# Asking for the experts' weights at an even pace over 44 experts instead of as soon as there is room

## The chip, the cores and the metric

The kernel runs on one core of a Trainium2 chip: TensorE (matrix products into PSUM), VectorE, ScalarE (activation functions), GpSimd and SyncE, each with its own instruction stream, and 16 DMA engines that move data between HBM and SBUF. The engines run apart from each other and meet through counting semaphores. The metric is the device time of one execution in microseconds.

## The reference

A gated cross attention followed by a mixture of experts, in float32, over 4 x 1024 tokens of width 256. The part that matters here is the second one. Each of 48 experts chooses its own 128 tokens (`cap`) by the router's logits:

```python
cap = int(CAP_FACTOR * T / E)                       # 128
logits = xf @ Wr.T
vals, idx = jax.lax.top_k(logits.T, cap)
w = jax.nn.softmax(vals, axis=-1)
xg = xf[idx]
h = jax.nn.gelu(jnp.einsum('ecd,esdm->ecsm', xg, W1) + b1[:, None], approximate=False)
y = jnp.einsum('ecsm,esmk->ecsk', h, W2) + b2[:, None]
y = y.reshape(E, cap, D) * w[..., None]
out = jnp.zeros_like(xf).at[idx.reshape(-1)].add(y.reshape(-1, D))
```

An expert has S = 4 slices; W1 of a slice is 256 x 256, W2 is 256 x 64. The expert's result is added into the rows of its tokens, and a token may belong to several experts.

## The kernel before, in words

First comes the attention over 32 tiles of 128 tokens, then the routing, then a loop over the 48 experts (E), which the change concerns. It starts about 390 us into the span. Every engine runs its own loop over e:

- TensorE, per expert: turn the gathered tokens (`turn_tokens`, L1158), the first layer in two halves (`hidden`, L1172), the second layer (`output`, L1185), and the turn back of the result (`turn_back`, L1196). In its order the halves of expert e stand around the second layer of expert e - 1.
- ScalarE: eight Gelus per expert (NM = 8), four after each half of `hidden` (L966). Each adds one to the semaphore `h_act`, which is thus a count of Gelus from 0 to 384.
- VectorE: `biased` (L833, adds the bias to the second layer's result), `turned` (L824, copies the turned tokens), `weigh` (L841, multiplies by the routing weight into one of two buffers `yo`).
- GpSimd: the gathers of an expert's row numbers and routing weights (`meta`, L442) and of its tokens (L451), some experts ahead, and the scatter (L460), an indirect DMA that adds the 128 weighted rows to the output in HBM. Since a token may occur in two experts, a scatter is issued only when the one before has landed (L459).
- SyncE: the weights. There are W = 12 buffers; experts 0 to 11 are loaded ahead of the loop. An expert's weights are five pieces of 256 KB: four slices of W1 (`load_w1`, L291) and W2 (`load_w2`, L295). Expert e goes into the buffer of expert e - 12. A slice of W1 is asked for once the Gelus that follow from the old slice are done, which is a count of `h_act`; W2 once the second layer of expert e - 12 is done (`y2_ps`). The pieces for experts 12 to 47 are 36 x 5 = 180.

TensorE's `hidden` waits for all five pieces of its expert. All DMAs, from whichever queue (SyncE's is called q1 in the profile, GpSimd's q0), run on the same 16 DMA engines.

Of the kernel before, what the change touches and what calls it, by code (L numbers as in the profile page):

```python
# [32 lines left out]
E, S, M, KO = 48, 4, 256, 64  # L33
# [23 lines left out]
W = 12  # L57
# [4 lines left out]
NM = S * 2  # L62
# [36 lines left out]
def chunk(i):  # L99

    a = CH * i
    n = min(CH, FLAT - a)
    return a, n, a // NK, (a + n - 1) // NK - a // NK + 1


def there(k, lag):
# [27 lines left out]
def build(nc, x, ctx_in, mask, g_xattn, g_ffn, Wq, Wk, Wv, Wo, Wr, W1, b1, W2, b2, out):  # L134
# [3 lines left out]
    with ExitStack() as ctx:  # L138
# [10 lines left out]
        s = {n: ctx.enter_context(nc.semaphore(n)) for n in names}  # L149
# [106 lines left out]
        free = kblk[0:LP].rearrange("p a f -> p (a f)")  # L256
# [17 lines left out]
        def block_ps(i):  # L274

            _, n, _, nh = chunk(i)
            to = score_ps[0:n, i, :] if i < 4 else bank[3][0:n, :]
            return to[:, 0:KC * B * DV * nh].rearrange("p (c b w) -> p c b w", c=KC, b=B)
# [3 lines left out]
        @block.sync  # L282
        def _(sp):
            def load_x(b, u):
                sp.dma_start(xpairs[:, 4 * b:4 * b + 4, u, :],
                             x[b, u * HALF:(u + 1) * HALF, :].rearrange("(j p) d -> p j d", p=P)
                             ).then_inc(x_in[2 * b + u], 16)

            def load_w1(e, *slices):
                for sl in slices or range(S):  # L290
                    sp.dma_start(w1[e % W][:, sl], W1[e][sl].rearrange("(p c) m -> p c m", c=KC)  # L291
                                 ).then_inc(w_in[e % W], 16)

            def load_w2(e):
                sp.dma_start(w2[e % W], W2[e].rearrange("s (p c) k -> p s c k", c=2)).then_inc(w_in[e % W], 16)  # L295

            def store_normed(b, j, u):

                sp.wait_ge(s["x2_ready"], 8 * b + 2 * j + u + 1)
                sp.dma_start(normed[one((8 * b + j + 4 * u) * P, P)], x2[:, u, :]).then_inc(x2_stored[u], 16)  # L300

            for dst, src, sem in ((wk, Wk, "wk_in"), (None, None, "ctx_in"), (wv, Wv, "wv_in"), (wq, Wq, "wts_in"),
                                  (wo, Wo, "wts_in")):
                if dst is None:
                    sp.dma_start(ctx_sb, ctx_in.rearrange("b k d -> k b d")).then_inc(s[sem], 16)
                else:
                    sp.dma_start(dst, src.rearrange("(k p) n -> p k n", p=P)).then_inc(s[sem], 16)
            load_x(0, 0)
            for i in range(1, 2 * B):
                load_x(i // 2, i % 2)  # L310
            for e in range(KEPT):
                load_w1(e)
                load_w2(e)
            with sp.Fori(0, B) as b:
                with sp.Fori(0, 4) as j:
                    store_normed(b, j, 0)
                    store_normed(b, j, 1)

                for u in range(2):
                    sp.dma_start(out[one(b, 1)][0][u * HALF:(u + 1) * HALF].rearrange("(j p) d -> p j d", p=P),  # L320
                                 xpairs[:, one(4 * b, 4), u, :]).then_inc(s["out_stored"], 16)

            sp.wait_ge(s["lg_ps"], NT)
            for e in range(KEPT + OVER_X, W):
                load_w1(e)
                load_w2(e)
            sp.wait_ge(s["out_stored"], 16 * 2 * B)
            for e in range(KEPT, KEPT + OVER_X):
                load_w1(e)
                load_w2(e)  # L330
            for e in range(W, E):

                for sl in range(S):
                    sp.wait_ge(s["h_act"], NM * (e - W) + 2 * sl + 2)
                    load_w1(e, sl)
                sp.wait_ge(s["y2_ps"], e - W + 1)
                load_w2(e)
            sp.wait_ge(s["out_stored"], 16 * 2 * B)

        @block.gpsimd  # L340
        def _(pool):
# [41 lines left out]
            def rstd(n, i, ln, ready, mid, done):  # L383

                _, mv, var, to = ln
                pool.wait_ge(s[ready], apart(pool, s, n + 1))
                pool.tensor_scalar(var[:, i, :], mv[:, i, 1:2], EPS, None, ALU.add).then_inc(s[mid], 1)  # L387
                pool.wait_ge(s[mid], 2 * n + 1)
                pool.tensor_tensor(to[:, i, 0:1], var[:, i, :], minus_half[:], ALU.pow).then_inc(s[mid], 1)  # L389
                pool.wait_ge(s[mid], apart(pool, s, 2 * n + 2))  # L390
                pool.tensor_scalar(to[:, i, 1:2], mv[:, i, 0:1], to[:, i, 0:1], -1.0, ALU.mult, ALU.mult
                                   ).then_inc(s[done], 1)
# [90 lines left out]
        def _(dve):  # L483
# [54 lines left out]
            def prepare_rest():  # L538
                for n, i in enumerate(CHUNKS):
                    if n in (0, 3):  # L540
                        dve.wait_ge(s["p_prep"], 6 if n else 5)
                    _, rows, _, nh = chunk(i)
                    link(dve.tensor_copy(vblk[0:rows].rearrange("p b (c i) w -> p c b i w", c=KC)
                                         [:, :, :, i, 0:nh * DV], block_ps(i)), True)
                assert prep[0] == V_BLOCKS
                dve.wait_ge(s["p_prep"], 7)
                link(dve.tensor_copy(wrT[:], bank[0][:, 0:KC * E].rearrange("p (c e) -> p c e", c=KC)))
                link(dve.tensor_copy(b2T[:], bank[0][:, KC * E:2 * KC * E].rearrange("p (c e) -> p c e", c=KC)))
                link(dve.tensor_copy(b1T[:].rearrange("p n c -> p c n"),
                                     bank[1][:, 0:2 * E * S].rearrange("p (c n) -> p c n", c=2)))  # L550
                assert prep[0] == V_PARAMS
                dve.wait_ge(s["a_prep"], A_GATE)
# [419 lines left out]
        def _(pe):  # L972
# [29 lines left out]
            for i in CHUNKS:  # L1002
                a, n, h0, nh = chunk(i)
                if i == CHUNKS[3]:
                    pe.wait_ge(s["v_prep"], V_KEYS)
                    pe.wait_ge(s["a_prep"], A_KEYS)
                for h in range(nh):

                    at = CH - (NK * (h0 + h) - a)
                    mm = pe.matmul(block_ps(i)[:, :, :, h * DV:(h + 1) * DV], shifted[:, at:at + n],  # L1010
                                   vheads[:, :, :, h0 + h, :], start=True, stop=True)
                if i in (CHUNKS[2], CHUNKS[-1]):
                    mm.then_inc(s["p_prep"], 1)
# [221 lines left out]
```

## Time and profile before

| what | us |
|---|---|
| median of three runs (676.87 to 682.07) | 679.0 |
| the profiled execution, its own time | 684.21 |
| its span, first to last instruction | 682.4 |
| TensorE busy | 577.8 |
| VectorE busy | 391.3 |
| ScalarE busy | 303.4 |
| GpSimd busy | 259.9 |

The span is what the profile divides into lines and stretches; the execution's own time lies 1.8 us above it. Issuing a DMA is not counted as busy time. A DMA's landing time runs from its issue to the semaphore that tells of its end. Scatters are counted from 0 to 47 in the order of their rows, as the experts are.

### The profile page before, as it was taken

The numbers are of one execution on the slowest core, as the hardware profiler recorded it, in microseconds if no ns is written. First come the engines' busy times: TensorE is split into PE (matmuls) and PEld (weight loads), VectorE is DVE, ScalarE is ACT, GpSimd is POOL, SyncE is SP. The second block draws the span as 40 slices with busy tenths as digits, with TensorE's granted clock in tenths as the row PEclk, the third lists the DMA queues.
The fourth block names the chain that finished last, engine by engine and source line by source line (L and its number), as shares of the span: only waits on it lengthen the run. The fifth ranks groups of instructions, "written<-read, shape, count | busy, mean of one in ns | idle before, by whom it ended". The sixth has DMA issues, their size and how long they took to land. (4 is left out here: it accounts for less than half of the span.)

```text
span 682.4 us, 14911 instructions
## 1 busy us (share of the span) xinstructions
PE 577.8 (85%) x4510; PEld 503.4 (74%) x4510; DVE 391.3 (57%) x1284; ACT 303.4 (44%) x879; POOL 259.9 (38%) x440
## 2 busy tenths in 40 slices
PE   5789999999999999996100499999999898899992
PEld 3568888888888888884000499998888787799991
DVE  2747679999999999999999022222212212222221
ACT  0246666666666666662002044443333333334440
POOL 3255631111111111111210665565555556467531
PEclk9779999999999999996555599999999999999996
DMA  8990000200020002000741199999999899873322
GB/s 237 359 358 21 17 17 16 78 17 15 15 77 15 16 11 77 15 22 16 241 137 38 46 270 295 273 290 253 256 258 270 215 280 249 232 186 57 57 28 23
DMA packets 79704, 91.35 MB, mean 134 GB/s; under 512 B 8453, under 2 KB 53158, under 8 KB 79654
## 3 DMA queue, kind: packets, MB, share of 16 engines
q1 hardware_dynamic: 67455, 76.88, 34.2%
q0 software_dynamic: 10752, 12.64, 11.9%
q10 hardware_dynamic: 1447, 1.18, 0.8%
q8 instruction: 29, 0.48, 0.3%
q14 instruction: 21, 0.17, 0.1%
HBM read 75.21 MB, written 15.47 MB: 133 GB/s over the span
## 5 line engine op out<-in xcount | busy, mean ns | idle before, releaser
L966 ACT ACTIVATE probT<-score_ps,b1T 128x128 f32<-128x128 f32 x384 | 109.5, 368 | 186.0 <-PE score_ps L1172 186.0
L1172 PE MATMUL score_ps<-xT,w 128*128 128x128 f32 x1024 | 134.5, 286 | 0.5 <-DVE xT L824 0.5
L1172 PEld LDWEIGHTS score_ps<-xT,w 128*128 128x128 f32 x1024 | 128.1, 200 | 2.6 <-DVE xT L824 0.9
L841 DVE TENSOR_SCALAR x<-bank,meta 128x256 f32<-128x256 f32 x48 | 23.2, 483 | 169.9 <-DMA out_dram<-x,meta 147.0
L460 POOL DMA_INDIRECT out_dram<-x,meta x48 | 77.5, 1616 | 97.7 <-DVE x L841 73.4
L1061 PE MATMUL score_ps<-kblk,qT 128*128 (+3 forms) x256 | 80.0, 452 | 2.6 <-DVE prob L631 1.3
L387 POOL TENSOR_SCALAR ln_var<-ln_mv 128x1 f32<-128x1 f32 x64 | 14.1, 220 | 176.0 <-DVE ln_mv L682 146.7
L1107 PE MATMUL score_ps<-proj,probT 124*128 (+4 forms) x640 | 74.3, 273 | 0.0
L1107 PEld LDWEIGHTS score_ps<-proj,probT 124*128 124x128 f32 (+1 forms) x640 | 74.0, 192 | 0.1
L1061 PEld LDWEIGHTS score_ps<-kblk,qT 128*128 128x128 f32 x256 | 44.7, 197 | 26.6 <-issue 18.9
L442 POOL DMA_INDIRECT meta<-table,slot_of x48 | 47.3, 986 | 32.5 <-DMA table<-prob 18.1
L833 DVE TENSOR_SCALAR o_sb<-bank,b2T 128x128 f32<-128x128 f32 x96 | 29.0, 343 | 46.1 <-PE bank L1185 46.1
L571 DVE MAX8 m<-work 112x8 f32<-112x256 f32 x128 | 53.7, 419 | 1.9 <-DVE work L558 1.4
L592 DVE FIND_INDEX8 i<-m,work 112x8 uint32<-112x256 f32 x128 | 53.5, 418 | 0.0
L1172 PE MATMUL score_ps<-xT,xall 128*128 128x128 f32 x384 | 49.8, 283 | 0.0
L581 DVE MATCH_REPLACE8 work<-m,work 112x256 f32<-112x256 f32 x120 | 49.0, 408 | 0.0
L890 ACT ACTIVATE probT<-bank 124x512 f32<-124x512 f32 (+1 forms) x96 | 46.8, 523 | 4.7 <-PE bank L1042 3.0
L1172 PEld LDWEIGHTS score_ps<-xT,xall 128*128 128x128 f32 x384 | 47.2, 197 | 0.8
L1042 PE MATMUL bank<-ident,prob 128*124 128x128 f32 (+1 forms) x320 | 45.6, 273 | 0.7 <-ACT probT L890 0.5
L883 ACT ACTIVATE xT<-bank 128x256 f32<-128x256 f32 x32 | 12.3, 385 | 65.0 <-PE bank L1027 65.0
L1149 PE MATMUL bank<-both,kblk 112*128 112x48 f32 x2 | 0.7, 430 | 45.8 <-DVE kblk L815 45.8
L389 POOL TENSOR_TENSOR ln_rstd<-ln_var,minus_half 128x1 f32<-128x1 f32 x64 | 36.6, 571 | 5.3
(180 smaller groups left out, 981.9 us busy)
## 6 DMA issues: line engine op xcount, KB each, us to landing
w<-in_L_ffn_W_dram SPq DMA_DIRECT2D x160, 256.0 KB, 4.2
xall<-in_L_ffn_W_dram SPq DMA_DIRECT2D x60, 256.0 KB, 4.2
proj<-in_L_ffn_W_dram SPq DMA_DIRECT2D x20, 256.0 KB, 4.0
xall<-in_x_dram SPq DMA_DIRECT2D x8, 512.0 KB, 10.3
normed<-x SPq DMA_DIRECT2D x32, 128.0 KB, 1.7
out_dram<-xall SPq DMA_DIRECT2D x8, 512.0 KB, 3.4
table<-prob ACTq DMA_DIRECT2D x2, 384.0 KB, 4.9
meta<-table,slot_of POOLq DMA_INDIRECT x48, 3.9
```

The costliest lines, as they stand in the source:

```text
L389: pool.tensor_tensor(to[:, i, 0:1], var[:, i, :], minus_half[:], ALU.pow).then_inc(s[mid], 1)
L442: pool.indirect_dma_start(meta[:, e, :], None, table, bass.IndirectOffsetOnAxis(ap=slot_of[:, e:e + 1], axis=0)).then_inc(meta_in[e % W], 16)
L460: pool.indirect_dma_start(out_rows, bass.IndirectOffsetOnAxis(ap=meta[:, e, 0:1].bitcast(U32), axis=0), yo[:, e % 2, :], None, compute_op= ...
L571: dve.max(m8[:, v, rr, :], work[:, r % 3, :]).then_inc(s["eight"], 1)
L581: dve.match_replace(work[:, (r + 1) % 3, :], m8[:, v, rr, :], work[:, r % 3, :], TAKEN).then_inc(s["taken"], 1)
L592: dve.max_index(i8[:, v, rr, :], m8[:, v, rr, :], work[:, r % 3, :]).then_inc(s["places"], 1)
L890: act.activation(probT[0:CH, v, q0:q1, :], bank[g % 2][0:CH, 0:P * (q1 - q0)] .rearrange("p (q t) -> p q t", t=P), ACT.Copy).then_inc(s["p ...
L966: act.activation(hT[:, e % 2, m, :], h_psum[e % 2][:, m, :], ACT.Gelu, bias=b1T[:].rearrange("p n c -> p (n c)")[:, NM * e + m:NM * e + m + 1]
L1042: mm = pe.transpose(bank[g % 2][0:n, (q - q0) * P:(q - q0 + 1) * P], prob[:, v, a:a + n], ident[:])
L1061: mm = pe.matmul(score_ps[:, q, (h0 - first) * NK:(h1 - first) * NK], qT[:, v, c, :], kblk[:, one(t // 8 * KC + c, 1), (h0 - c * HH) * NK: ...
L1107: mm = pe.matmul(pv_psum[:, h0 * DV:(h0 + nh) * DV], probT[0:n, v, q, :], vblk[0:n, one(t // 8, 1), q, 0:nh * DV], start=(q == 0), stop=(q ...
L1172: mm = pe.matmul(h_psum[e % 2][:, m, :], w1[e % W][:, sl, k, c::2], xgT[:, e % 2, k, :], start=(k == 0), stop=(k == KC - 1))
```

## The change

SyncE's wait ahead of each of the 180 pieces becomes a wait for a Gelu count out of a new function, `paced`. It is the larger of two counts: the one at which the place is free (`free`, as before), and 8 plus an even step, 8 x 44 / 180 = 1.956 Gelus per piece. W2 gets such a wait too, ahead of its old one. The order of the pieces, their sizes and what every other engine does are the same.

```diff
+def paced(e, piece):
+
+    free = NM * (e - W) + 2 * min(piece, S - 1) + 2
+    return max(free, NM + (NM * (E - W + 8) * ((S + 1) * (e - W) + piece)) // ((S + 1) * (E - W)))
...
                 for sl in range(S):
-                    sp.wait_ge(s["h_act"], NM * (e - W) + 2 * sl + 2)
+                    sp.wait_ge(s["h_act"], paced(e, sl))
                     load_w1(e, sl)
+                sp.wait_ge(s["h_act"], paced(e, S))
                 sp.wait_ge(s["y2_ps"], e - W + 1)
                 load_w2(e)
```

The counts, worked out from these lines, for the four slices of W1 and for W2 (before, W2 waited for the second layer of expert e - 12 instead of a count):

| expert | before | after |
|---|---|---|
| 12 | 2, 4, 6, 8, - | 8, 9, 11, 13, 15 |
| 30 | 146, 148, 150, 152, - | 184, 185, 187, 189, 191 |
| 47 | 282, 284, 286, 288, - | 350, 352, 354, 356, 358 |

## Rows read from the trace of the kernel before

**Rows 1.** The page's chain that ended last, by line, with shares of the span.
```profile
DMA out_dram<-x,meta 26%; PE score_ps L1172 9%; PE bank L1185 2%; DVE x L841 2%; PE bank L1158 1%; DMA table<-prob 1%; DVE kblk L131 1%; PE bank L1196 1%; POOL meta L442 0%; DMA xn<-normed,meta 0%; POOL out_dram L460 0%; ACT prob L952 0%; DVE counts L767 0%; DVE counts L768 0%; DVE kblk L765 0%
```

**Rows 2.** Timeline, GpSimd's scatters 0, 10, 33, 34, 44, 46, 47: start, us, what.
```profile
398.91 1.64 POOL L460 DMA_INDIRECT out_dram<-x,meta  x1 [0.94 <-DVE x L841]
...
462.86 1.62 POOL L460 DMA_INDIRECT out_dram<-x,meta  x1 [1.87 <-DVE x L841]
...
607.42 1.62 POOL L460 DMA_INDIRECT out_dram<-x,meta  x1 [1.44 <-DVE x L841]
612.15 1.62 POOL L460 DMA_INDIRECT out_dram<-x,meta  x1 [0.57 <-DVE x L841]
...
659.08 1.55 POOL L460 DMA_INDIRECT out_dram<-x,meta  x1 [3.00 <-DMA out_dram<-x,meta]
...
669.05 1.55 POOL L460 DMA_INDIRECT out_dram<-x,meta  x1 [3.76 <-DVE x L841]
673.63 1.55 POOL L460 DMA_INDIRECT out_dram<-x,meta  x1 [3.03 <-DMA out_dram<-x,meta]
```

**Rows 3.** The chain of waits in order of time: start, us, what.
```profile
411.27 5.79 DMA out_dram<-x,meta
...
417.11 0.76 issue
417.87 5.92 DMA out_dram<-x,meta
```

**Rows 4.** The scatters by tile, stretch 398 to 607, then 612 to 660.
```profile
L460 POOL DMA_INDIRECT out_dram<-x,meta x33: 1619/1625/1639, 398.9 to 601.8; - x33
...
DMA to landing us min/median/max: 4.3/5.5/6.7
...
L460 POOL DMA_INDIRECT out_dram<-x,meta x11: 1552/1619/1633, 612.1 to 659.1; - x11
...
DMA to landing us min/median/max: 3.7/3.9/4.7
```

**Rows 5.** Timeline, TensorE's second layer, the first two and last two experts.
```profile
394.47 1.09 PE L1185 MATMUL bank<-probT,w 128*64 128x128 f32 x16
399.92 1.09 PE L1185 MATMUL bank<-probT,w 128*64 128x128 f32 x16
...
664.67 1.09 PE L1185 MATMUL bank<-probT,xall 128*64 128x128 f32 x16
669.17 1.09 PE L1185 MATMUL bank<-probT,proj 128*64 128x128 f32 x16 [1.10 <-ACT probT L966]
```

**Rows 6.** Timeline, SyncE's queue, early in the loop, and its last piece.
```profile
401.06 0.38 SPq L295 DMA_DIRECT2D w<-in_L_ffn_W_dram  x1
401.48 3.40 SPq L291 DMA_DIRECT2D w<-in_L_ffn_W_dram  x4
...
605.69 0.38 SPq L295 DMA_DIRECT2D proj<-in_L_ffn_W_dram  x1
```

**Rows 7.** DMA queues, packets, MB, share of 16 engines: 398 to 460, then 460 to 600.
```profile
q1 hardware_dynamic: 12707, 15.06, 73.5%
q0 software_dynamic: 2160, 2.57, 23.5%
...
q1 hardware_dynamic: 24589, 29.39, 63.4%
q0 software_dynamic: 4904, 5.77, 27.5%
```

**Rows 8.** The weights' pieces by tile w, stretch 386 to 620: issue ns, landing.
```profile
L291 SPq DMA_DIRECT2D w<-in_L_ffn_W_dram x96: 327/382/1584, 390.5 to 577.4; - x96
...
DMA to landing us min/median/max: 2.9/3.9/5.3
```

**Rows 9.** Timeline, ScalarE's Gelus of one expert.
```profile
400.03 1.14 ACT L966 ACTIVATE probT<-score_ps,b1T 128x128 f32<-128x128 f32 x4 [0.96 <-PE score_ps L1172]
403.38 1.14 ACT L966 ACTIVATE probT<-score_ps,b1T 128x128 f32<-128x128 f32 x4 [2.21 <-PE score_ps L1172]
```

## The prediction

> **What bounds the kernel now.** Start with the chain of waits. It puts 26% of the span on one transfer, the scatter that adds an expert's weighted rows to the output [rows 1]. So the next view is GpSimd's timeline of that line, L460 [rows 2]. Scatter 0 is issued at 398.91, scatter 33 at 607.42: 208.5 us for 33 scatters, 6.32 us each. From 612.15 (scatter 34) to 659.08 (scatter 44) it is 46.9 us for ten, 4.7 us each. What is between two scatters stands in the chain in order of time [rows 3]: the transfer itself (5.79 us), then 0.76 us until the next one is issued, because L459 lets a scatter go only when the one before has landed. So a period is the landing time plus about 0.8 us.
>
> The landing time is what differs between the two stretches [rows 4]: a median of 5.5 us (4.3 to 6.7) for scatters 0 to 32, a median of 3.9 us (3.7 to 4.7) for the eleven from 612.15 on. What ends between them is the stream of weights: SyncE asks for its last piece at 605.69 [rows 6].
>
> TensorE is the other bound. The products of L1185 close each expert. They start 5.45 us apart where nothing stalls them (394.47, 399.92) [rows 5], so 46 periods from the first, at 394.47, would take 250.7 us; the 47th starts at 664.67, 270.2 us later. TensorE therefore waits 19.5 us in all. It gets ahead of the scatters while it can, is then held by them (L840 lets VectorE weigh an expert only when the scatter of two experts before has landed, and the bias copy and TensorE's turn back queue behind that on VectorE), and runs free again once the weights are in. In that free part the scatters catch up by 5.45 - 4.7 = 0.75 us per expert, and they have just caught up at the end: scatter 46 leaves at 669.05, right behind TensorE's last full expert, and scatter 47 at 673.63 [rows 2, 5]. Both chains end together now. A gain has to come out of the loaded scatters, and at most 19.5 us of it counts.
>
> **The change part by part.** No instruction is added on an engine except one wait for the Gelu count ahead of each second-layer piece, on SyncE, which has nothing else queued but the wait at its very end: nothing. The order of pieces stays. The bytes stay.
>
> *When pieces are asked for.* Before, five pieces per expert follow as soon as their quarter is free: the second-layer piece at 401.06, then four of the first layer from 401.48 within 3.40 us [rows 6]. Afterwards piece i is asked for at Gelu 8 + 1.956 i: 4.09 pieces per expert, two or three in each run of four Gelus. An expert has two such runs of 1.14 us, 3.35 us apart here (400.03, 403.38) [rows 9]. So the rate falls to 82%, and the longest cluster from three pieces or more to about two.
>
> *Are weights late?* The last piece is asked for at Gelu 358, in the second half of expert 44 (8 Gelus an expert, counted from 0). Expert 47's first product stands two experts behind that on TensorE, 2 x 5.45 = 10.9 us. Pieces land 2.9 to 5.3 us after their issue [rows 8]. So some 5 us of cover are left and I cost this at nothing. Earlier experts have more cover, since the pace gains on use. Were the cover gone, each late piece would cost its lateness once, at the end, a few us at most.
>
> *How many scatters run beside weights.* Before, 33. The last piece is asked for at 605.69, when TensorE has just finished expert 35 and scatter 32 is in the air: scatters run about two and a half experts behind. Afterwards the last piece goes out in expert 44, so scatters 0 to 42 are loaded: 43. The rest, four periods, cost 4.7 us each. So the last scatter is issued at 398.9 + 43 P + 4 x 4.7 = 417.7 + 43 P, where P is the loaded period; today it is 673.6. The change breaks even at P = 5.95 (a landing of 5.15 us).
>
> *The loaded period.* This is the term that the trace before does not show; its bounds are these. From above, 6.32 us, the period of today, since nothing makes a piece dearer. From below, 5.45 us: below that TensorE is the bound and a faster scatter is hidden. To choose between them I take the DMA share of the two queues [rows 7]. From 398 to 460, TensorE at its free pace, the weights' queue (q1) takes 73.5% of the 16 engines and the gathers and scatters (q0) 23.5%: 97% together. In an expert's 5.45 us that is 4.01 us for five pieces, 0.80 each, and 1.28 us for the rest. At 4.09 pieces it is 3.27 + 1.28 = 4.55 us: 84% at TensorE's pace, 80% at a period of 5.7. From 97% to about 82% a queue in front of a transfer should shrink by more than in proportion. For a queue speaks the spread of landings: 2.4 us between the extremes under weights (4.3 to 6.7), 1.0 us without (3.7 to 4.7) [rows 4]; a fixed toll would not widen it. Against it speaks the stretch from 460 to 600: q1 at 63.4% and q0 at 27.5%, 91%, and the scatters are hardly quicker there: 6.40 us a period over the ten from 398.91 to 462.86, 6.29 over the 23 from there to 607.42 [rows 2]. So I do not take full relief. I take a landing of 4.9 us, between the lowest loaded one (4.3) and today's median (5.5), P = 5.7.
>
> *The sum.* 417.7 + 43 x 5.7 = 662.8, against 673.6 for the last scatter's issue: 10.8 us less. What lies behind it (landing and the kernel's end, to 682.4) stays. The profiled execution had 684.2 us, the median of the three runs is 679.0; I take the difference off the median: 668 us.
>
> **The rivals.**
> *TensorE becomes the bound.* If landings fall to 4.65 us or less, P is 5.45 and the whole 19.5 us go: 679 - 19.5 = 659.5. For it: 84% leaves room, and clusters are shorter. Against it: the 91% stretch gave nothing.
> *The delay goes with the bytes.* Every piece may cost the scatters the same wherever it falls. Today's surplus is 33 x (6.32 - 4.7) = 53.5 us; spread over more scatters it is still 53.5 us, and 398.9 + 47 x 4.7 + 53.5 = 673.3: no change, 679. For it: at 91% and at 97% the scatter costs alike. Against it: the spread.
> *A toll for company: slower.* If a scatter pays for weights being under way at all, and not for how many, ten more scatters pay it. At today's 6.32 us the sum is 417.7 + 271.8 = 689.5, 16 us more: 695; at a toll reduced by a tenth of the surplus (P = 6.16), 682.6, 9 us more: 688. It decides from P = 5.95 on. For it: the equal landings of the two stretches. Against it: even today landings of 4.3 us occur beside weights.
> On this the Trainium skill has a rule (DMA: Bandwidth & Descriptors, section Queues, rings and completion order): each DMA engine takes turns between the queue rows that have work, a packet at a time. By that rule a scatter would pay for the presence of weights' packets, not for the length of the line behind them, which is this rival; its time would be 688 to 695. The median loaded landing of 5.5 us agrees with it, the spread from 4.3 to 6.7 us does not.
> *The pace does nothing.* Were the Gelu count reached only after the old conditions anyway, the asks would not move. It can't be: for expert 30 the thresholds are 184 to 191 in place of 146 to 152, four experts later.
>
> **How the numbers follow.** Partial relief (P from 5.5 to 5.8, 7 to 17 us less): 0.36. TensorE as the bound: 0.18. Bytes, within 6.8 us either way (P from 5.8 to 6.11): 0.29. Toll: 0.17. One per cent is 6.8 us, about what a measurement here can tell from no change; the first two are faster by more than that, 0.54, the third is the same, 0.29, the last slower, 0.17. The likeliest is 668; its own range is 662 to 672. Faster than 659 is not to be had while TensorE's pace stays; at the other end P = 6.11 gives 686. Range 659 to 686.
>
> **What would show it.** In the changed kernel's trace SyncE's last piece should leave in expert 44, some 45 to 50 us later than 605.69. GpSimd's L460 should have a period near 5.7 us up to scatter 42 or so, and landings with a median near 4.9. The DMA share from 460 to 600 should be near 80 to 85%. L1185 should wait clearly less than 19.5 us in all. A weight wait at L1172 in the last experts would show the cover gone. A loaded median of 5.2 us or more makes the forecast wrong; a median below 4.7, with L1185 at 5.45 throughout, makes it too careful.

## The result, and the profile after

The changed kernel takes 675.1 us against 679.1 us, medians of 20 runs each; the ratio is 0.992 (95% interval 0.9894 to 0.9947), some 5.4 us less. The medians are of all runs and lie 4.0 us apart; the ratio, like every ratio below, leaves out the few executions that were in a slower state (the profile that the forecast was made from is of one), and no loop is given for the run with five at once, whose only profile is of such an execution. The change makes the kernel faster, but by less than one per cent and by half of the 11 us that were forecast.

The page of the kernel after, its span and its chain by line, answers to [rows 1]:

```profile
span 668.1 us, 14947 instructions
...
DMA out_dram<-x,meta 31%; DVE x L848 2%; PE score_ps L1179 1%; POOL meta L449 1%; DMA table<-prob 1%; DVE kblk L137 1%; DMA xn<-normed,meta 0%; POOL out_dram L467 0%; POOL xn L458 0%; PE bank L1165 0%; DVE counts L774 0%; ACT prob L959 0%; DVE counts L775 0%; PE bank L1192 0%; POOL x2T L458 0%
```

The scatter has a larger share of the chain than before (31% against 26%), and TensorE's first layer, which had 9%, has 1%. (Lines after the new function are up by 6 or 7: L460 is L467, L1185 is L1192, L295 is L301.)

GpSimd's timeline, scatters 0, 41, 42, 46 and 47, for [rows 2]:

```profile
394.43 1.64 POOL L467 DMA_INDIRECT out_dram<-x,meta  x1 [0.35 <-DVE x L848]
...
630.93 1.58 POOL L467 DMA_INDIRECT out_dram<-x,meta  x1 [2.58 <-DVE x L848]
636.02 1.57 POOL L467 DMA_INDIRECT out_dram<-x,meta  x1 [3.51 <-DVE x L848]
...
654.78 1.55 POOL L467 DMA_INDIRECT out_dram<-x,meta  x1 [3.63 <-DVE x L848]
659.36 1.55 POOL L467 DMA_INDIRECT out_dram<-x,meta  x1 [3.03 <-DMA out_dram<-x,meta]
```

SyncE's last piece, for [rows 6], and TensorE's second layer, first and 47th expert, for [rows 5]:

```profile
632.34 0.38 SPq L301 DMA_DIRECT2D proj<-in_L_ffn_W_dram  x1
```

```profile
389.99 1.09 PE L1192 MATMUL bank<-probT,w 128*64 128x128 f32 x16
...
644.59 1.09 PE L1192 MATMUL bank<-probT,xall 128*64 128x128 f32 x16
```

42 scatters are loaded, at (636.02 - 394.43) / 42 = 5.75 us; the last five periods take 4.67 us each. From scatter 0 to scatter 47 it is 264.9 us, 9.8 us less than the 274.7 us before. TensorE's 46 periods take 254.6 us; it waits 3.9 us instead of 19.5. It is done early now: scatter 46 leaves 10.2 us after the 47th expert's second layer began, before it was 4.4 us. So the scatters alone set the end now, as the forecast's sum had it.

This profile is of one execution, though, and 4.5 us of its shorter span lie ahead of scatter 0 (394.4 against 398.9), which the change cannot touch: in a second profile of the kernel before it is 394.2. That profile and a second one of the changed kernel stand below; there the stretch from scatter 0 to scatter 47 shrinks by 5.3 us.

The DMA queues from 460 to 600, for [rows 7]:

```profile
q1 hardware_dynamic: 22461, 26.81, 61.5%
q0 software_dynamic: 5459, 6.40, 25.1%
```

### The profile page after: what moved, and what is told of

It is laid out like the page before. It is cut to its first block and busy times, and to the rows that moved or that the text cites. A ratio compares the mean times of both kernels' runs of the same rounds, so it can differ in the third digit from the quotient of the medians.

```text
span 668.1 us, 14947 instructions
## 1 busy us (share of the span) xinstructions
PE 570.1 (85%) x4510; PEld 501.7 (75%) x4510; DVE 392.1 (59%) x1284; ACT 303.5 (45%) x879; POOL 260.0 (39%) x440
## 5 line engine op out<-in xcount | busy, mean ns | idle before, releaser
L1179 PE MATMUL score_ps<-xT,w 128*128 128x128 f32 x1024 | 133.1, 284 | 0.5 <-DVE xT L831 0.5
L467 POOL DMA_INDIRECT out_dram<-x,meta x48 | 77.5, 1616 | 87.3 <-DVE x L848 52.8
L1068 PE MATMUL score_ps<-kblk,qT 128*128 (+3 forms) x256 | 78.3, 444 | 1.9 <-DVE prob L638 1.3
L396 POOL TENSOR_TENSOR ln_rstd<-ln_var,minus_half 128x1 f32<-128x1 f32 x64 | 36.6, 571 | 5.3
```

The source lines that it names most:

```text
L467: pool.indirect_dma_start(out_rows, bass.IndirectOffsetOnAxis(ap=meta[:, e, 0:1].bitcast(U32), axis=0), yo[:, e % 2, :], None, compute_op= ...
L1068: mm = pe.matmul(score_ps[:, q, (h0 - first) * NK:(h1 - first) * NK], qT[:, v, c, :], kblk[:, one(t // 8 * KC + c, 1), (h0 - c * HH) * NK: ...
L1179: mm = pe.matmul(h_psum[e % 2][:, m, :], w1[e % W][:, sl, k, c::2], xgT[:, e % 2, k, :], start=(k == 0), stop=(k == KC - 1))
```

## The experiments

The question was why the loaded scatters got quicker: because fewer pieces come per scatter (the rate), because fewer come at once (the cluster), because each piece costs a scatter the same wherever it falls (the bytes), or for another reason. "Loop" is the time from the issue of scatter 0 to that of scatter 47 in a run's profile, "loaded" the number of scatters up to the last piece and their mean period.

| run | ratio to before (95%) | loop, us | loaded |
|---|---|---|---|
| before, first and second profile | 1 | 274.7, 272.6 | 33 at 6.32, 33 at 6.24 |
| change, first profile | 0.992 (0.9894 to 0.9947) | 264.9 | 42 at 5.75 |
| change, second profile | 0.9909 (0.9875 to 0.9942) | 267.3 | 42 at 5.81 |
| even steps over 36 experts | 0.9917 (0.9889 to 0.9945) | 266.5 | 34 at 6.05 |
| five at once, over 44 | 1.0169 (1.0118 to 1.0219) | - | - |
| no pieces | 0.975 (0.9701 to 0.9799) | 255.1 | 0 |
| beat behind scatter and gather, 4.4 pieces | 0.9875 (0.9836 to 0.9914) | 263.8 | 41 at 5.75 |
| the same, 5 pieces | 0.995 (0.9917 to 0.9984) | 268.3 | 36 at 5.98 |
| beat ahead of the scatter, 4.4 pieces | 1.0525 (1.048 to 1.057) | 306.7 | 41 at 6.80 |
| beat right behind the scatter, 4.4 pieces | 0.9746 (0.9688 to 0.9804) | 255.1 | 41 at 5.51 |
| the same, 5 pieces | 0.978 (0.9725 to 0.9835) | 260.7 | 36 at 5.81 |
| even over 36, two Gelus later | 0.9994 (0.9956 to 1.0032) | 270.0 | 34 at 6.15 |
| the change, two Gelus later | 0.9811 (0.9766 to 0.9855) | 260.0 | 42 at 5.64 |

**Both kernels once more.** No edit.

> The kernel before once more, unchanged, for a second profile. The first one had 274.7 us between the issues of scatter 0 and scatter 47 and a loaded period of 6.32 us. If that execution was an ordinary one, this one has 273 to 276 us there. If the forecast went wrong because that profile showed the scatters slower than they mostly are, this one has some 268 to 271 us (period 6.15 to 6.2) and the stretch ahead of the loop differs as well.

> The changed kernel, unchanged, for a second profile. Its first one had 264.9 us between scatters 0 and 47, a loaded period of 5.75 us, but also 4.5 us less ahead of the loop than the profile of before, which the change cannot touch. If the gain of an ordinary execution is half of what that profile shows, this one has 268 to 271 us and a loaded period of 5.83 to 5.90; if it is all there, 264 to 266. Time against before: 0.990 to 0.995.

Scatters 0, 33 and 47 of the kernel before, from GpSimd's timeline of the second profile:

```profile
394.16 1.64 POOL L460 DMA_INDIRECT out_dram<-x,meta  x1 [1.03 <-DVE x L841]
...
600.15 1.62 POOL L460 DMA_INDIRECT out_dram<-x,meta  x1 [0.82 <-DVE x L841]
...
666.72 1.55 POOL L460 DMA_INDIRECT out_dram<-x,meta  x1 [2.95 <-DMA out_dram<-x,meta]
```

And of the changed kernel's second profile scatters 0, 42 and 47, then the landings of its scatters from 393 to 600 (by tile):

```profile
395.91 1.64 POOL L467 DMA_INDIRECT out_dram<-x,meta  x1 [0.80 <-DVE x L848]
...
640.05 1.57 POOL L467 DMA_INDIRECT out_dram<-x,meta  x1 [4.18 <-DVE x L848]
...
663.24 1.55 POOL L467 DMA_INDIRECT out_dram<-x,meta  x1 [2.92 <-DMA out_dram<-x,meta]
```

```profile
DMA to landing us min/median/max: 3.9/5.0/6.4
```

Each came out between its two expectations. The loop of the profile that the forecast was made from is 2 us longer than the second one's (274.7 against 272.6), and the changed kernel's first is 2 us shorter than its second. 272.6 to 267.3 is 5.3 us, what the ratio gives. TensorE's 46 periods take 268.1 us in the second profile of before and 256.8 us in that of the change, so there it waits 17.4 and 6.1 us.

**The rate or the cluster.** The first run keeps the old rate with even steps, the second keeps the new rate and asks for five pieces at once.

```diff
-    return max(free, NM + (NM * (E - W + 8) * ((S + 1) * (e - W) + piece)) // ((S + 1) * (E - W)))
+    return max(free, NM + (NM * (E - W) * ((S + 1) * (e - W) + piece)) // ((S + 1) * (E - W)))
```

> The pieces at even steps, but over 36 experts: 1.6 Gelus a piece, five pieces an expert as before, the last one asked for near expert 36. Only the clusters are taken apart, the rate is that of before. If the clusters make the landings long, the loaded period falls from 6.32 to some 5.9 and the time by 8 to 12 us (ratio 0.984 to 0.988). If the rate does it, or if the delay goes with the bytes, the period and the time stay within 3 us of before (0.996 to 1.004).

```diff
-    free = NM * (e - W) + 2 * min(piece, S - 1) + 2
+    free = NM * (e - W) + NM
...
-                    sp.wait_ge(s["h_act"], paced(e, sl))
+                    sp.wait_ge(s["h_act"], paced(e, 0))
                     load_w1(e, sl)
-                sp.wait_ge(s["h_act"], paced(e, S))
```

> The rate of the change (4.09 pieces per expert over 44 experts), but the five pieces of an expert asked for at one moment, every 9.78 Gelus. Only the rate falls, the clusters are as long as they can be. If the clusters matter, landings under a cluster stay at 5.5 us or more, and with 43 loaded scatters the time is 5 to 14 us above before (1.007 to 1.02). If the rate matters alone, the time is that of the changed kernel (0.990 to 0.995). If the delay goes with the bytes, it is that of before.

The first missed both its marks and still says most: at the old rate the gain is that of the change (0.9917 against 0.992), so the 44 experts are not what brings it. The DMA engines are as full from 460 to 600 as in the kernel before, q1 and q0 together 92% against 91% [rows 7]:

```profile
q1 hardware_dynamic: 26150, 30.82, 66.5%
q0 software_dynamic: 5383, 6.34, 25.5%
```

Nor did the lower rate help in the second: it loses 1.7%, within the range named for clusters. Between the change and the even steps over 36 the surplus is the same, 42 x (5.75 - 4.67) = 45 us and 34 x (6.05 - 4.68) = 47 us, as if by bytes; against before, 33 x (6.24 - 4.75) = 49 us, it is not much less. But five at once, with the same bytes, lose where the change gains, so what a piece costs is not fixed, and the rate alone does not set it.

**The floor.** The 180 pieces are left out, and TensorE's wait for weights goes by the first load of a buffer; experts 12 to 47 compute with old weights, so the output is not the reference's.

```diff
-            for e in range(W, E):
...
-                    load_w1(e, sl)
...
-                load_w2(e)
...
-                    pe.wait_ge(w_in[e % W], WLOADS * (e // W + 1))
+                    pe.wait_ge(w_in[e % W], WLOADS)
```

> The kernel before without the 180 pieces: experts 12 to 47 use the weights that lie in the buffers, so the output is not the reference's; all else is the same. This gives the floor. If the scatters' landings beside weights are all that holds TensorE, the landings stay at 3.8 to 3.9 us, TensorE never stalls in the loop, and the loop takes 254 to 256 us between scatters 0 and 47, 18 to 19.5 us less than before (ratio 0.971 to 0.975). If something else holds it, the time stays above that.

Landings by tile over the whole loop, then TensorE's second layer, first and 47th expert:

```profile
DMA to landing us min/median/max: 3.7/3.9/5.1
```

```profile
391.73 1.09 PE L1178 MATMUL bank<-probT,w 128*64 128x128 f32 x16
...
642.31 1.09 PE L1178 MATMUL bank<-probT,xall 128*64 128x128 f32 x16
```

250.6 us for 46 periods, 5.45 each: nothing but the weights' packets held the loop, and 2.5% is all there is.

**The place against the scatter.** The pieces now follow the scatters, 4.4 to one, by a beat of GpSimd: a one-element write that adds one to a new semaphore `go`, for which SyncE waits. Three kernels differ in nothing but the beat's place among GpSimd's instructions: behind the scatter and the next gather of `meta`, right behind the scatter, or ahead of it.

```diff
+def turn_of(e, piece):
+    return max(e - W, (10 * ((S + 1) * (e - W) + piece)) // 44) + 1
...
-                    sp.wait_ge(s["h_act"], NM * (e - W) + 2 * sl + 2)
+                    sp.wait_ge(s["go"], turn_of(e, sl))
                     load_w1(e, sl)
+                sp.wait_ge(s["go"], turn_of(e, S))
                 sp.wait_ge(s["y2_ps"], e - W + 1)
...
                 scatter(e)
+                pool.memset(beat[:, e:e + 1], 0.0).then_inc(s["go"], 1)
                 if e + META < E:
                     gather_meta(e + META)
```

(shown: right behind the scatter)

> The pieces tied to the scatters instead of to the Gelus, 4.4 per scatter: GpSimd gives a beat on a semaphore of its own (a one-element write) behind each scatter and the gather that follows it, some 3 us after the scatter's issue, and SyncE asks then. The weights' packets then fall behind the scatter's rows and ahead of the next one's. If it is the place of the weights against the scatter that makes the landing long, landings fall to 4.0 to 4.6 us, TensorE is the bound, and the time is 13 to 19 us below before (0.972 to 0.981). If the delay goes with bytes or clusters alone, it is no better than the change (0.990 or above, as all pieces come in clusters of four or five).

> The same tie, 4.4 pieces per scatter, but with the beat given just ahead of each scatter's issue, so that the weights' packets meet the scatter's. Same rate, same clusters as with the beat behind. If the place matters, landings are 5.8 to 6.8 us for the 41 scatters up to the last piece, and the time is 10 to 30 us above before (1.015 to 1.045). If only rate and cluster matter, it takes as long as the kernel with the beat behind the scatter, within 3 us.

With the same pieces at the same number per scatter, in the same clusters, the beat ahead takes 1.0525 and the beat behind the gather 0.9875: 44 us by the place alone. The beat ahead overshot its range. It is not the beat itself that costs: its unloaded periods are 4.65 us, as elsewhere. Landings with the beat ahead, 393 to 600:

```profile
DMA to landing us min/median/max: 4.7/6.0/7.0
```

When a scatter's packets move by themselves shows in the DMA view of one unloaded scatter, that issued at 643.14 in the second profile of before (40 slices of 0.1 us from 643.1; digits are tenths of the engines' time):

```profile
DMA  0000000000000000000008955998998530000000
```

Its packets move from 2.1 to 3.3 us after the issue. With the beat ahead, scatter 16 (issued at 503.20) has none of its packets in that stretch, but weights (DMA view, 505.3 to 506.5), and both queues move in the next 2.1 us (506.5 to 508.6); with the beat right behind the scatter, whose run follows below, scatter 17 (issued at 492.61) has the stretch almost to itself (494.7 to 495.9):

```profile
q1 hardware_dynamic: 162, 0.22, 81.0%
...
q0 software_dynamic: 191, 0.22, 54.2%
q1 hardware_dynamic: 498, 0.32, 51.8%
```

```profile
q0 software_dynamic: 112, 0.11, 96.4%
q1 hardware_dynamic: 11, 0.02, 7.1%
```

So the packets of a scatter among weights can start over a microsecond late, and then move beside theirs. As a sign of the weights that it meets, take their share just before its packets are due, from 1.0 to 2.5 us after the issue (in so short a stretch the view can give more than 100%). That share (q1, DMA view of the stretch for one scatter) in the second profile of before, scatter 16, then with the beat ahead, scatter 16:

```profile
q1 hardware_dynamic: 314, 0.48, 99.3%
```

```profile
q1 hardware_dynamic: 279, 0.51, 94.1%
```

Over scatters 15 to 20 it is 81 to 104% before (second profile), 94 to 114% with the beat ahead, 27 to 92% in the changed kernel's second profile and 4 to 88% with the beat right behind. Six scatters are few, though: the even steps over 36 experts two Gelus later, a run below that gains nothing, have 24 to 90%. In the changed kernel scatters 16 and 20, with the issues around them:

```profile
q1 hardware_dynamic: 333, 0.33, 92.4%
...
q1 hardware_dynamic: 62, 0.11, 26.8%
```

```profile
489.76 1.63 POOL L467 DMA_INDIRECT out_dram<-x,meta  x1 [1.82 <-DVE x L848]
496.41 1.62 POOL L467 DMA_INDIRECT out_dram<-x,meta  x1 [2.47 <-DVE x L848]
...
514.22 1.63 POOL L467 DMA_INDIRECT out_dram<-x,meta  x1 [1.28 <-DVE x L848]
519.85 1.62 POOL L467 DMA_INDIRECT out_dram<-x,meta  x1 [1.45 <-DVE x L848]
```

With 92.4% ahead of it a scatter lands in 5.8 us and its period is 6.65 us, with 26.8% it is 4.8 and 5.63 us. These are the two ends. In between, a single scatter follows its share loosely: scatter 18, with 72.2%, has a period of 6.37 us, and over the 42 loaded scatters of this profile share and landing have a correlation of only 0.23.

**An earlier beat, and the rate again.** The beat behind the gather had missed its mark (0.972 to 0.981). With 5 pieces per scatter in place of 4.4 (`// 50` for `// 44`) it lost 5 us more:

> The beat behind each scatter, with five pieces per scatter instead of 4.4, so that all are asked for over 36 scatters. The cluster is 2.1 us of issues in place of 1.8 us, and its end comes nearer to the next scatter's rows. If the place alone matters, landings are up to 0.3 us longer than with 4.4 pieces while pieces come, for fewer scatters, and the time is within 3 us of that kernel. If the rate mattered, it would be 5 us or more slower than that kernel.

So its pieces seem still to reach the next scatter, and the longer cluster the more (the share just ahead, over all loaded scatters, is 60% with 4.4 pieces and 81% with 5). The beat was moved 1.3 us ahead, as in the diff above, and run with 4.4 and with 5 pieces:

> The beat behind the scatter's issue and ahead of the gather that follows it, so 1.3 us earlier than in the run with the beat behind both; 4.4 pieces per scatter. There the weights' packets still filled a good half of the time in which the next scatter's rows were to start. If the place decides, that overlap goes, landings have a median of 4.1 to 4.5 us, the period is held by TensorE at 5.45 to 5.5, and the time is 15 to 19 us below before (0.972 to 0.978). If the place had done what it can, it stays at 0.985 to 0.990.

> The same earlier beat, five pieces per scatter, all asked for over 36 scatters: the rate of before. If the place decides and the rate does not, the time is within 3 us of the same beat with 4.4 pieces. If a higher rate costs something of its own, it is 4 us or more above that.

Scatters 0, 41 and 47 with 4.4 pieces, then TensorE's second layer, first and 47th expert:

```profile
396.94 1.64 POOL L467 DMA_INDIRECT out_dram<-x,meta  x1 [0.97 <-DVE x L849]
...
622.95 1.58 POOL L467 DMA_INDIRECT out_dram<-x,meta  x1 [2.29 <-DMA out_dram<-x,meta]
...
652.04 1.56 POOL L467 DMA_INDIRECT out_dram<-x,meta  x1 [2.91 <-DMA out_dram<-x,meta]
```

```profile
392.49 1.09 PE L1193 MATMUL bank<-probT,w 128*64 128x128 f32 x16
...
643.15 1.09 PE L1193 MATMUL bank<-probT,xall 128*64 128x128 f32 x16
```

0.9746 is the floor's ratio with all pieces loaded: TensorE's 46 periods take 250.7 us. It beats both kernels. The DMA engines are no emptier for it: from 460 to 600 they are at 94%, where the kernel before had 91% [rows 7]:

```profile
q1 hardware_dynamic: 24657, 29.50, 64.7%
q0 software_dynamic: 5691, 6.76, 29.1%
```

With 5 pieces the ratio is 0.978, some 2 us more, and the intervals overlap; but the loop of its one profile is 5.6 us longer (260.7 against 255.1). So with a good place the rate of before still gains most of the 2.5%, and whether five pieces per scatter cost something of their own is open.

**Is it the even steps or the place they get?** The same steps, two Gelus later, over 36 experts (`E - W` for `E - W + 8`) and over 44.

```diff
-    return max(free, NM + (NM * (E - W + 8) * ((S + 1) * (e - W) + piece)) // ((S + 1) * (E - W)))
+    return max(free, NM + 2 + (NM * (E - W + 8) * ((S + 1) * (e - W) + piece)) // ((S + 1) * (E - W)))
```

> The even steps over 36 experts, all two Gelus later (10 + 1.6 i in place of 8 + 1.6 i). Rate and step are those of the run over 36 experts; only the place against the Gelus moves, and with it the place against the scatters, by about half a run of Gelus. If even steps as such make the gain, the time stays within 3 us of that run (0.988 to 0.996). If the gain came from the place that the pieces happened to get, it moves by 4 us or more, either way.

> The change itself, all asks two Gelus later (10 + 1.956 i). With a step of nearly two Gelus each run of four gets two pieces whether or not they are shifted, so the place against the scatters hardly moves. If the place decides, the time is within 3 us of the changed kernel (0.988 to 0.996), unlike the steps of 1.6, where the same shift took the whole gain. If two Gelus of delay cost something in themselves, it loses 4 us or more (0.997 and above).

Over 36 the shift takes the whole gain (0.9994 against 0.9917). Over 44 it doubles it (0.9811 against 0.992), which I had not expected: that two pieces fall into each run of Gelus does not pin the place. So neither even steps as such nor the rate make the gain. What is left is the place that the pieces happen to take against the scatters. For these kernels, whose pieces go by Gelus, that is argued and not set by hand; for it speaks the weights' share from 1.0 to 2.5 us after the issue, as a mean over all loaded scatters of each profile (the DMA view of each, as above):

| run | mean share, % | loaded period, us |
|---|---|---|
| beat ahead of the scatter, 4.4 pieces | 99 | 6.80 |
| before, first and second profile | 95, 94 | 6.32, 6.24 |
| even over 36, two Gelus later | 84 | 6.15 |
| beat behind scatter and gather, 5 pieces | 81 | 5.98 |
| even steps over 36 experts | 72 | 6.05 |
| the change, two Gelus later | 71 | 5.64 |
| change, first and second profile | 61, 61 | 5.75, 5.81 |
| beat behind scatter and gather, 4.4 pieces | 60 | 5.75 |
| beat right behind the scatter, 5 pieces | 56 | 5.81 |
| beat right behind the scatter, 4.4 pieces | 50 | 5.51 |

The period falls with the share on the whole. The change two Gelus later does not fit: its share is higher than the change's and its period shorter. So this share is not all of the place, and why that shift doubles the gain stays open.

## Why the prediction was wrong, point by point

**What bounds the kernel: right.** The scatters' chain, its period as landing plus 0.8 us, and TensorE's 5.45 us behind it all hold; the floor without pieces is 2.5%, 17 us by the ratio, where 19.5 us were worked out from the first profile; in the second one TensorE waits 17.4 us.

**When pieces are asked for: the expert right, the time wrong.** The last piece leaves at 632.3, 26.7 us later than before (36.6 us between the second profiles). The 45 to 50 us that the forecast named for it were worked out wrongly: nine experts are 49 us, but TensorE waits 15.6 us less in all, and its first second layer starts 4.5 us earlier in this profile.

**Late weights, the number of loaded scatters: right.** 42 scatters are loaded, 43 were named. TensorE's waits fell from 19.5 to 3.9 us, and in its list of waits the first layer never waits for weights, so none were late.

**The loaded period: the step that failed.** The forecast put it so: "From 97% to about 82% a queue in front of a transfer should shrink by more than in proportion", and took a landing of 4.9 us, P = 5.7. The landings came near (median 5.0 us, P = 5.75 and 5.81), the DMA share less so: from 460 to 600 it fell to 86.6% and, in the second profile, 85.6%, where 80 to 85 were named. With the second profiles the sum goes as follows: the forecast's loop was 662.8 - 398.9 = 263.9 us, the changed kernel takes 267.3 us, 3.4 us more, as each of 42 loaded scatters takes 0.11 us more than the 5.7 us of the sum and one scatter fewer is loaded; and the kernel before takes 272.6 us, 2.1 us less than the profile that the forecast started from. Together that is 5.5 us, the difference between 10.8 and 5.3. So the number was missed by a little in a term that multiplies, and by an execution that was not the ordinary one.

But the reason given for the term was wrong as well, and that P came within 0.1 us of it was luck. At 92% and the old rate even steps gain as much, and two Gelus later they gain nothing; with the beat right behind the scatter the engines are at 94% and the loop is at its floor. What sets the loop with the beats is where the weights fall against the scatter, not how full the engines are. The row that spoke against the forecast, equal landings at 91% and 97% in the kernel before, was the one to follow: the fuller stretch did not have the longer landings. A slip in the chances' bounds beside it: P = 5.5 would be 19.4 us less by the forecast's own sum, not 17.

**The rivals.** *TensorE becomes the bound* did not come about with this change, but does with the beat right behind the scatter. *The delay goes with the bytes* is the rival that came nearest in size, since 0.992 lies inside its 1%; as a mechanism it falls with the two beats, 1.0525 and 0.9746 for the same bytes. *A toll for company* falls with the same pair, in which every loaded scatter has weights under way somewhere in its period; what is left of it is that weights beside a scatter's own packets do cost it. The rule of the Trainium skill that stood with it (DMA: Bandwidth & Descriptors, section Queues, rings and completion order) is that a DMA engine finishes a whole packet of one queue before it turns to the next. The trace agrees as far as both queues move at once when a scatter's packets have started (54.2% and 51.8% with the beat ahead, scatter 16). By that rule a scatter could also wait at its start for the packet in hand. Whether that makes the 1.2 us by which the packets of scatter 16 start late, or something else does, no run here tells.

## What to carry to other kernels

Where a serial chain of small transfers shares the DMA engines with a bulk stream, look first at where the bulk falls within the chain's period, and only then at how much there is of it. Tie the bulk to the chain itself, so that it is asked for just behind each small transfer's issue: here that brought the whole 2.5% that the stream had cost. A pace tied to something else gives a place by chance: here a shift by two Gelus took the gain away over 36 experts and doubled it over 44.

## What the runs showed of the hardware that was not expected

The same 180 pieces, at 4.4 per scatter, cost nothing or 52 us of loop (255.1 or 306.7, with 255.1 without pieces), by a beat that GpSimd gives right behind a scatter or right ahead of it. And the engines' mean share does not tell it: at 94% from 460 to 600, with the beat right behind the scatter, the loop is at its floor; at 91%, in the kernel before, it takes 272.6 and 274.7 us; at 73%, with the beat ahead, 306.7 us. What counts for a scatter of 128 KB, by these runs, is the stretch just ahead of and in its own packets, which move from 2.1 to 3.3 us after the issue where nothing else does.
